# A four-stage graph network on eight cores: a new order on all engines, bias rows padded to 128, and the scores of four heads in one operation

## The chip, the cores and the metric

The kernel runs on the 8 cores of one Trainium2 chip. Each core takes 16 of the 128 batch items and all weights; the cores do not talk to each other. A core has five engines with an instruction queue each, and each queue is worked off strictly in order: TensorE (PE), VectorE (DVE), ScalarE (ACT), GpSimd (POOL) and SyncE (SP, which only issues DMA here). They wait for each other through semaphores. The metric is the device time of the slowest core, in microseconds, median of the runs. One profiled execution gives the trace from which all rows below are read.

## What is computed

The reference, cut to its core (`_layernorm` has no weights here; `L3` has its own, with `g` and `be`):

```python
x = layernorm(x + L0(x, adj))     # causal attention, one head, adj added to the scores
x = layernorm(x + L1(x, adj))     # graph attention, leaky relu of s1 + s2, softmax over the neighbours
x = layernorm(x + L2(x, adj))     # two graph convolutions, then LSTMs
x = layernorm(x + L3(x, adj))     # Chebyshev step, 4-head transformer, MLP

# L2
h = relu(einsum('ts,bsh->bth', adj, x @ Wg0 + bg0))
h = relu(einsum('ts,bsh->bth', adj, h @ Wg1 + bg1))
for p in 1..4:                    # windows of p tokens, an LSTM over each, its last state put back
    last = lstm(h in windows of p);  h[:, p-1::p] = last

# L3
h  = relu(layernorm((2 * L / lam_max - I) @ x @ Wc + bc) * g1 + be1)      # lam_max by eigvalsh
x1 = h + x
scores = q k^T / sqrt(32), masked where adjacency <= 0, for 4 heads of 32
x2 = layernorm(x1 + softmax(scores) v @ Wo + bo)
out = layernorm(x2 + gelu(x2 @ W1 + b1) @ W2 + b2)
```

x is (128, 128, 128): 128 items of 128 tokens with 128 features.

## The kernel before

All data of a core stays in SBUF. The 16 items are worked on in four groups of four items (`GROUP = 4`, tiles of 128 x 512), and in the MLP in eight pairs (`MLP_ITEMS`).

Each step of a stage is a small function (`keys`, `exps`, `t_scores`, ...) that waits for semaphores and issues one to sixteen instructions on one engine. Four tables of words, `TENSOR`, `SCALAR`, `VECTOR` and `GPSIMD`, say in which order each engine takes these steps. `t_scores:3` means: call `scores` of the transformer with index 3. So the order on every queue is written out, stages overlap where the tables put them side by side, and a step that waits holds up all behind it in its queue.

The stages, by the name of their steps:

- **Attention of layers 0 and 1** (`turn_x`, `keys`, `values`, `scores`, `turn_probs`, `mix`), indices 0 to 7: four groups of layer 0, four of layer 1. Beside it run 26 squarings of a matrix for the largest eigenvalue (`squaring`, `sum_diagonal`) and the splitting of the LSTM's weights in a high and a low part (`turn_W`).
- **Graph convolutions** (`spread_1`, `project_1`, `spread_2`, `project_2`), indices 0 to 3 for the groups. `project_1` and `project_2` begin with the bias matmul: 9 rows against 9 rows, which makes a product of two sums of three bf16 parts, `rowsum9` and `bg9` (lines 849 and 871).
- **LSTM cells** (`token_products`, `state_products`, `gates`, `tanh_cell`, `fresh_part`, `kept_part`, `hidden`, `split_*`). Index c = 2k + b: cell k of 11, chain b of 2. Chain 0 holds groups 0 and 1, chain 1 groups 2 and 3. Even indices are chain 0, odd ones chain 1. Matmuls (lines 992 to 994) are 512, 336 or 256 columns wide. The cells of one chain follow each other: products, gates on ScalarE, cell update on VectorE, tanh on ScalarE, `hidden` on VectorE, next products.
- **Transformer** (`t_...`), per group g. `t_project` and `t_out` begin with a bias matmul of 3 rows (`bias_rows`, line 1118). `t_mask:n` (n = 4g + h) puts the mask of head h in PSUM bank h by a 128-row matmul (line 1177), once the exponentials of that head in the group before are done. `t_scores` adds q times k (line 1186), 32 rows per head; one operation takes two heads, so that it has eight indices. Then come `t_max` (VectorE, line 1338), `t_exps` (ScalarE, line 1252), `t_turn_probs`, `t_copy_pT`, `t_mix`.
- **MLP** (`m_...`), per pair of items. `m_down` begins with a bias matmul of 3 rows (line 1464). `m_rstd3`, `m_rstd4` and `m_skip` run on POOL.

A float32 matmul shows as two records of PE in the trace, so a step with four matmuls of 128 columns is "x8".

Of the kernel before, what the change touches and what calls it, by code (L numbers as in the profile page):

```python
# [65 lines left out]
def run(ops, order):  # L66
# [8 lines left out]
    turn_adj:0 turn_qkv:0 sum_squares:0 fuse:0 squaring:0 turn_x:0 sum_diagonal:1 squaring:1 turn_rows:0 keys:0  # L75
    squaring:2 turn_x:1 values:0 sum_diagonal:3 fuse_layer_1:0 squaring:3 scores:0 keys:1 turn_x:2 squaring:4 scores:1
    sum_diagonal:5 values:1 squaring:5 turn_probs:0 squaring:6 keys:2 sum_diagonal:7 turn_x:3 squaring:7 scores:2
    squaring:8 mix:0 turn_probs:1 keys:3 values:2 sum_diagonal:9 mix:1 turn_probs:2 squaring:9 turn_W:0 values:3
    squaring:10 scores:3 turn_x:4 sum_diagonal:11 mix:2 scores:4 values:4 squaring:11 turn_x:5 turn_probs:3 turn_W:1
    squaring:12 mix:3 scores:5 values:5 turn_x:6 sum_diagonal:13 turn_probs:4 turn_W:2 squaring:13 mix:4 squaring:14  # L80
    turn_W:3 scores:6 sum_diagonal:15 turn_probs:5 turn_x:7 squaring:15 turn_W:4 values:6 mix:5 scores:7 spread_1:0
    turn_probs:6 squaring:16 values:7 mix:6 sum_diagonal:17 project_1:0 turn_probs:7 squaring:17 turn_W:5 spread_2:0
    squaring:18 spread_1:1 mix:7 sum_diagonal:19 project_1:1 turn_W:6 spread_2:1 squaring:19 project_2:0 spread_1:2
    squaring:20 project_2:1 project_1:2 token_products:0 sum_diagonal:21 spread_2:2 squaring:21 token_products:2
    squaring:22 project_2:2 sum_diagonal:23 spread_1:3 squaring:23 project_1:3 token_products:4 squaring:24 spread_2:3
    token_products:6 project_2:3 sum_diagonal:25 state_products:6 token_products:1 squaring:25 token_products:3
    rayleigh_product:0 token_products:8 token_products:10 state_products:10 rayleigh_sums:0 token_products:5
    token_products:12 token_products:7 state_products:12 state_products:7 token_products:14 token_products:9
    token_products:16 state_products:16 token_products:11 state_products:11 token_products:18 state_products:18
    token_products:13 state_products:13 token_products:20 state_products:20 t_turn_h:0 token_products:15 t_turn_h:1  # L90
    token_products:17 state_products:17 t_spread:0 token_products:19 t_project:0 state_products:19 token_products:21
    state_products:21 t_turn_x1:0 t_turn_h:2 t_mask:0 t_mask:1 t_mask:2 t_queries:0 t_spread:1 t_keys:0 t_project:1
    t_scores:0 t_mask:3 t_turn_h:3 t_values:0 t_scores:1 t_mask:4 t_turn_x1:1 t_spread:2 t_keys:1 t_queries:1
    t_values:1 t_turn_probs:0 t_project:2 t_mask:5 t_scores:2 t_mask:6 t_turn_probs:1 t_turn_probs:2 t_turn_probs:3
    t_mask:7 t_scores:3 t_mix:0 t_turn_x1:2 t_mask:8 t_mask:9 t_mask:10 t_turn_mixed:0 t_queries:2 t_keys:2 t_spread:3
    t_out:0 t_turn_probs:4 t_project:3 t_turn_probs:5 t_mask:11 t_values:2 t_scores:4 t_turn_probs:6 t_turn_probs:7
    t_scores:5 t_turn_x1:3 t_mix:1 t_mask:12 t_queries:3 t_mask:13 t_turn_mixed:1 t_keys:3 m_turn:0 t_out:1
    t_turn_probs:8 t_mask:14 t_turn_probs:9 t_values:3 t_scores:6 t_mask:15 t_turn_probs:10 t_turn_probs:11 t_scores:7
    t_mix:2 m_turn:1 t_turn_probs:12 t_turn_mixed:2 m_up:0 t_out:2 m_turn:2 t_turn_probs:13 t_turn_probs:14
# [5 lines left out]
    exps:1 copy_xT:3 copy_probT:1 copy_keys:3 exps:2 copy_values:2 normalise_a:0 copy_probT:2 high_W:0 copy_xT:4
    copy_values:3 normalise_a:1 exps:3 copy_xT:5 small_slopes:4 copy_probT:3 high_W:1 copy_values:4 exps:4
    normalise_a:2 small_slopes:5 copy_xT:6 copy_probT:4 high_W:2 exps:5 normalise_a:3 high_W:3 copy_values:5
    small_slopes:6 copy_xT:7 high_W:4 copy_probT:5 exps:6 normalise_a:4 small_slopes:7 copy_values:6 copy_probT:6
    copy_m1:0 copy_values:7 exps:7 copy_probT:7 normalise_a:5 high_W:5 copy_m1:1 high_W:6 normalise_a:6 relu_2:0
# [1564 lines left out]
```

## Time and profile before

| | us |
|---|---|
| three timed runs | 275.1, 276.93, 277.29 |
| median | 276.93 |
| span of the profiled execution, slowest core (core 4) | 274.0 |
| spans of the eight cores | 271.0 to 274.0 |
| mean granted TensorE clock of core 4 | 0.951 |

The span runs from the first to the last instruction on the core. What lies around it is not in the trace; the timed runs are 1.1 to 3.3 us above the span, the median 2.9. The rows below are of core 4. A row of the timeline gives start, length and the number of records merged in it; since matmuls overlap in the pipeline, the cost of one is the distance from its start to the start of the next row, not its length.

### The profile page before, as it was taken

The numbers are of one execution on the slowest core, as the hardware profiler recorded it, in microseconds if no ns is written. First come the engines' busy times: TensorE is split into PE (matmuls) and PEld (weight loads), VectorE is DVE, ScalarE is ACT, GpSimd is POOL, SyncE is SP. The second block draws the span as 40 slices with busy tenths as digits, with TensorE's granted clock in tenths as the row PEclk, the third lists the DMA queues.
The fourth block names the chain that finished last, engine by engine and source line by source line (L and its number), as shares of the span: only waits on it lengthen the run. The fifth ranks groups of instructions, "written<-read, shape, count | busy, mean of one in ns | idle before, by whom it ended". The sixth has DMA issues, their size and how long they took to land.

```text
span 274.0 us, 5055 instructions; the slowest of 8 cores (271.0 to 274.0 us)
## 1 busy us (share of the span) xinstructions
PE 232.8 (85%) x1550; PEld 194.0 (71%) x1550; DVE 205.1 (75%) x696; ACT 157.6 (58%) x431; POOL 72.8 (27%) x141
## 2 busy tenths in 40 slices
PE   2999999999999988959996876989999999998500
PEld 1687888888678767848995765668788797865300
DVE  3456989988976699979896998676657574499962
ACT  1147679884585486575564343478949599242312
POOL 1035323232110002003200531212212021058874
PEclk9999999999999999995998998999999999999955
DMA  5982000000000000000000000000000000000102
GB/s 149 256 229 51 2 4 0 1 4 0 2 0 0 5 0 0 0 0 2 0 2 1 0 0 0 2 1 4 0 2 0 0 4 0 4 0 1 57 20 78
DMA packets 8988, 6.05 MB, mean 22 GB/s; under 512 B 1241, under 2 KB 7938, under 8 KB 8962
## 3 DMA queue, kind: packets, MB, share of 16 engines
q1 hardware_dynamic: 8530, 5.54, 7.8%
q8 instruction: 12, 0.20, 0.3%
q10 hardware_dynamic: 432, 0.20, 0.2%
q14 instruction: 14, 0.11, 0.1%
HBM read 4.67 MB, written 1.05 MB: 21 GB/s over the span
## 4 chain that ended last, share of the span: by engine, by line
PE 62%; DVE 14%; ACT 7%; issue 7%; POOL 6%; DMA 1%; POOLq 0%; ACTq 0%; DVEq 0%
PE bank L992 7%; PE bank L994 6%; PE bank L993 6%; ACT gate L1034 4%; PE bank L1215 3%; PE bank L699 3%; PE bank L532 3%; POOL mlp_rstd L1582 2%; PE bank L663 2%; DVE tr_st L281 2%; PE bank L655 2%; PE bank L648 2%; PE bank L1229 2%; PE bank L852 2%; ACT raw L1252 1%
## 5 line engine op out<-in xcount | busy, mean ns | idle before, releaser
L1034 ACT ACTIVATE gate<-bank,cols 128x512 f32<-128x512 f32 (+2 forms) x78 | 39.8, 564 | 25.4 <-PE bank L994 24.4
L992 PE MATMUL bank<-token_high,W_high 128*128 128x512 f32 (+2 forms) x78 | 28.3, 363 | 6.9 <-DVE token_high L1091 3.2
L994 PE MATMUL bank<-token_low,W_high 128*128 128x512 f32 (+2 forms) x78 | 27.2, 349 | 0.0
L993 PE MATMUL bank<-token_high,W_low 128*128 128x512 f32 (+2 forms) x78 | 27.1, 348 | 0.0
L981 POOL CAST token_high<-H 128x256 fp32r<-128x256 f32 (+2 forms) x12 | 9.2, 774 | 66.4 <-DVE token_low L1096 66.4
L1252 ACT ACTIVATE raw<-bank,tr_top 128x128 f32<-128x128 f32 x64 | 22.6, 391 | 2.7 <-DVE tr_top L1338 1.8
L992 PEld LDWEIGHTS bank<-token_high,W_high 128*128 128x128 f32 x78 | 16.0, 205 | 9.8 <-DVE token_high L1091 5.0
L1409 POOL TENSOR_SCALAR tr_var<-tr_mv 128x4 f32<-128x4 f32 x12 | 3.3, 278 | 61.7 <-DVE tr_mv L289 61.7
L1040 ACT ACTIVATE gate<-cell 128x512 f32<-128x512 f32 (+2 forms) x22 | 11.1, 513 | 10.4 <-DVE cell L1068 7.0
L994 PEld LDWEIGHTS bank<-token_low,W_high 128*128 128x128 f32 x78 | 16.1, 207 | 1.2
L993 PEld LDWEIGHTS bank<-token_high,W_low 128*128 128x128 f32 x78 | 16.1, 207 | 0.9
L992 PE MATMUL bank<-state_high,W_high 128*128 128x256 f32 (+2 forms) x48 | 15.5, 322 | 1.2 <-DVE state_low L1083 1.2
L993 PE MATMUL bank<-state_high,W_low 128*128 128x256 f32 (+2 forms) x48 | 15.1, 314 | 0.0
L994 PE MATMUL bank<-state_low,W_high 128*128 128x256 f32 (+2 forms) x48 | 15.0, 313 | 0.0
L1215 PEld LDWEIGHTS bank<-tr_val,raw 128*128 128x128 f32 x128 | 14.6, 192 | 0.4
L1215 PE MATMUL bank<-tr_val,raw 128*128 128x128 f32 (+3 forms) x128 | 14.8, 274 | 0.0
L1252 ACT ACTIVATION_READ_ACCUMULATOR raw<-bank,tr_top 128x1 f32 x64 | 14.7, 230 | 0.0
L1096 DVE TENSOR_TENSOR token_low<-H,token_high 128x512 fp32r<-128x512 f32 (+2 forms) x22 | 13.8, 634 | 0.2
L1411 POOL TENSOR_TENSOR tr_rstd<-tr_var,half 128x4 f32<-128x4 f32 x12 | 12.9, 1075 | 1.8
L738 ACT ACTIVATE prob<-score,top 128x128 f32<-128x128 f32 x32 | 12.4, 393 | 0.7 <-DVE top L780 0.7
L1582 POOL TENSOR_TENSOR mlp_rstd<-mlp_var,half 128x2 f32<-128x2 f32 x16 | 12.0, 747 | 2.7 <-DVE prob L1529 0.5
L1488 ACT ACTIVATE H<-bank,cols 128x256 f32<-128x256 f32 x16 | 7.1, 476 | 8.1 <-PE bank L1455 8.1
(229 smaller groups left out, 662.6 us busy)
## 6 DMA issues: line engine op xcount, KB each, us to landing
X<-in_x_dram SPq DMA_DIRECT2D x4, 256.0 KB, 4.2
out_dram<-x SPq DMA_DIRECT2D x8, 128.0 KB, 1.8
W<-in_L_gnn_W_dram SPq DMA_DIRECT2D x2, 128.0 KB, 3.2
Wqkv<-in_L_gnn_Wqkv_dram SPq DMA_DIRECT2D x1, 192.0 KB, 2.8
rep<-in_L_gnn_g_dram SPq DMA_DIRECT2D x3, 64.0 KB, 4.3
rep<-in_L_gnn_be_dram SPq DMA_DIRECT2D x3, 64.0 KB, 5.1
bg<-bpart SPq DMA_DIRECT2D x9, 0.5 KB, 1.7
rowsum<-bpart SPq DMA_DIRECT2D x9, 0.2 KB, 1.7
```

The source lines that it names most:

```text
L738: x = nc.scalar.activation(t["prob"][:, b, k, :], t["score"][:, b, k, :], ACT.Exp, bias=t["top"][:, b, k:k + 1], accum_out=t["total"][:, b ...
L981: nc.gpsimd.tensor_copy(view(t["lstm"]["token_high"][k % 2], k, b), tokens(t, k, b)).then_inc(s["token_high"][b], 1)
L992: nc.tensor.matmul(bank(t, k, b, g), W[0], view(high, k, b), start=start, stop=False)
L993: nc.tensor.matmul(bank(t, k, b, g), W[1], view(high, k, b), start=False, stop=False)
L994: return nc.tensor.matmul(bank(t, k, b, g), W[0], view(low, k, b), start=False, stop=stop)
L1034: nc.scalar.activation(view(L["gate"][g], k, b), bank(t, k, b, g), ACT.Tanh if g == G else ACT.Sigmoid, bias=t["cols"][:, q * GATES + g:q ...
L1040: nc.scalar.activation(view(L["gate"][I], k, b), view(L["cell"], k, b), ACT.Tanh).then_inc(s["tanh"][b], 1)
L1096: vec.tensor_tensor(view(L["token_low"][k % 2], k, b), tokens(t, k, b), view(L["token_high"][k % 2], k, b), ALU.subtract) \
L1215: x = nc.tensor.matmul(flat(b_mix)[:, cols], T["probT"][:, h, k, :], flat(T["val"][:, g % 2])[:, cols], start=True, stop=True)
L1252: x = nc.scalar.activation(T["prob"][:, h, k, :], t["psum"][h][:, k, :], ACT.Exp, bias=T["top"][:, h, k:k + 1], accum_out=T["total"][:, h, ...
L1411: nc.gpsimd.tensor_tensor(rs[:, :], var[:, :], t["half"][:, :], ALU.pow).then_inc(s["norms"][n]["rstd_ready"], 1)
L1582: nc.gpsimd.tensor_tensor(rs[:, b, :], var[:, b, :], t["half"][:, 0:PART], ALU.pow).then_inc(norm["rstd_ready"], 1)
```

## The change

Three things change.

1. **Rows of zeros.** `ones3`, `rowsum9`, `bg9` and `bias3` get 128 rows in place of 3 or 9. Three memsets on POOL set the last three to zero at the start, and SP waits for them (`rows_zeroed`) before it loads the bias parts into the first rows. The 24 bias matmuls read 128 rows then.
2. **Four heads in one operation.** `t_scores` has four indices, one for each group, and its loop goes over the four heads for each item. What waited for `scores_done` counts by groups.
3. **A new order** in all four tables.

```diff
-        ones3=sb("ones3", [3, P], BF16), half=sb("half", [P, GROUP]), powhalf=sb("powhalf", [P, 1]),
+        ones3=sb("ones3", [P, P], BF16), half=sb("half", [P, GROUP]), powhalf=sb("powhalf", [P, 1]),
...
-        rowsum9=sb("rowsum9", [9, P], BF16), bg9=sb("bg9", [9, 2, P], BF16), Wg=sb("Wg", [P, 2, P]),
-        cols=sb("cols", [P, 20]), bias3=sb("bias3", [3, 3, P], BF16), Wx=sb("Wx", [P, 5, P]),
+        rowsum9=sb("rowsum9", [P, P], BF16), bg9=sb("bg9", [P, 2, P], BF16), Wg=sb("Wg", [P, 2, P]),
+        cols=sb("cols", [P, 20]), bias3=sb("bias3", [P, 3, P], BF16), Wx=sb("Wx", [P, 5, P]),
...
+    sync.wait_ge(s["rows_zeroed"], 1)
     sync.wait_ge(s["parts_ready"], 3)
...
         nc.gpsimd.memset(t["ones3"][:, :], 1.0).then_inc(s["ident_ready"], 1)
+        nc.gpsimd.memset(t["bias3"][:, :, :], 0.0)
+        nc.gpsimd.memset(t["rowsum9"][:, :], 0.0)
+        nc.gpsimd.memset(t["bg9"][:, :, :], 0.0).then_inc(s["rows_zeroed"], 1)
...
-    def scores(n):
-        g, half = divmod(n, 2)
+    def scores(g):
+
         pe.wait_ge(s["q_copied"], g + 1)
         pe.wait_ge(s["k_copied"], g + 1)
         for k in range(GROUP):
-            for h in (2 * half, 2 * half + 1):
+            for h in range(HEADS):
...
     def copy_q(g):
-        after(act, s["scores_done"], 2 * g)
+        after(act, s["scores_done"], g)
...
     def row_max(n):
         g, h = divmod(n, HEADS)
-        dve.wait_ge(s["scores_done"], g * 2 + h // 2 + 1)
+        dve.wait_ge(s["scores_done"], g + 1)
...
-    t_turn_probs:0 t_turn_probs:1 t_turn_probs:2 t_turn_probs:3 t_mask:7 t_scores:1 t_mix:0 t_turn_x1:2 t_mask:8 t_mask:9
```

The last line stands for the tables; what their words do on the engines is shown at three places. (Line numbers of the changed kernel are 6 higher from line 600 on.)

On PE, from the end of the last LSTM cell to the scores of the first transformer group, the kernel before has these rows (`ident,x` is `t_turn_x1`, `ident,H` `t_turn_h`, `head_mask` a mask, `res,Wx` queries and keys, `lapT` `t_spread`, `bias` with the row behind it `t_project`, `kT,qT` the scores, `Wx,res` the values):

```order
L1151 MATMUL bank<-ident,x 128x128 x4
L1126 MATMUL bank<-ident,H 128x128 x4
L1177 MATMUL bank<-head_mask,identb 128x512 x3
L1158 MATMUL bank<-res,Wx 128x512
L1135 MATMUL bank<-lapT,X 128x128 x4
L1162 MATMUL bank<-res,Wx 128x512
L1118 MATMUL bank<-bias,ones 128x512
L1143 MATMUL bank<-Wx,probT 128x128 x4
L1186 MATMUL bank<-kT,qT 128x128 x8
L1177 MATMUL bank<-head_mask,identb 128x512
L1126 MATMUL bank<-ident,H 128x128 x4
L1169 MATMUL bank<-Wx,res 128x128 x4
```

The changed kernel has, in the same place on PE:

```order
L1157 MATMUL bank<-ident,x 128x128 x4
L1183 MATMUL bank<-head_mask,identb 128x512 x3
L1164 MATMUL bank<-res,Wx 128x512
L1132 MATMUL bank<-ident,H 128x128 x4
L1168 MATMUL bank<-res,Wx 128x512
L1183 MATMUL bank<-head_mask,identb 128x512
L1141 MATMUL bank<-lapT,X 128x128 x4
L1192 MATMUL bank<-kT,qT 128x128 x16
L1124 MATMUL bank<-bias,ones 128x512
L1149 MATMUL bank<-Wx,probT 128x128 x4
L1175 MATMUL bank<-Wx,res 128x128 x4
L1183 MATMUL bank<-head_mask,identb 128x512 x2
```

All four masks and the keys stand ahead of the scores now, `t_project` of group 1 behind them, and the scores are one row of 16 matmuls in place of two of 8.

On DVE, at the last two cells of LSTM chain 1 (`state_low` ends cell 19, `H<-gate` ends cell 21; `tr_rstd,rep` is `t_shift:0`, `x<-res,X` is `t_skip:0`, which makes the input of `t_turn_x1:0`), before:

```order
L1083 TENSOR_TENSOR state_low<-gate,state_high 128x256
L1325 SCALAR_TENSOR_TENSOR res<-res,tr_rstd,rep 128x128 x4
L1058 TENSOR_TENSOR gate<-gate 128x256
L1066 TENSOR_TENSOR gate<-gate,cell 128x256
L1068 TENSOR_TENSOR cell<-gate 128x256
L1332 SCALAR_TENSOR_TENSOR x<-res,X 128x512
L1078 TENSOR_TENSOR H<-gate 128x256
```

and in the changed kernel:

```order
L1089 TENSOR_TENSOR state_low<-gate,state_high 128x256
L1331 SCALAR_TENSOR_TENSOR res<-res,tr_rstd,rep 128x128 x4
L1338 SCALAR_TENSOR_TENSOR x<-res,X 128x512
L1064 TENSOR_TENSOR gate<-gate 128x256
L1072 TENSOR_TENSOR gate<-gate,cell 128x256
L1074 TENSOR_TENSOR cell<-gate 128x256
L1084 TENSOR_TENSOR H<-gate 128x256
```

`t_skip:0` has moved ahead of the three steps of cell 21's update.

On ACT, in the middle of the LSTM (336 columns: chain 0, cells 10 and 12; 512 columns: chain 1, cells 5 and 7; `bank,cols` are gates, `cell` a tanh), before:

```order
L1034 ACTIVATE gate<-bank,cols 128x336 x4
L1034 ACTIVATE gate<-bank,cols 128x512 x3
L1040 ACTIVATE gate<-cell 128x336
L1040 ACTIVATE gate<-cell 128x512
L1034 ACTIVATE gate<-bank,cols 128x336 x4
L1034 ACTIVATE gate<-bank,cols 128x512 x4
```

and in the changed kernel:

```order
L1040 ACTIVATE gate<-bank,cols 128x336 x4
L1046 ACTIVATE gate<-cell 128x336
L1040 ACTIVATE gate<-bank,cols 128x512 x3
L1046 ACTIVATE gate<-cell 128x512
L1040 ACTIVATE gate<-bank,cols 128x336 x4
L1046 ACTIVATE gate<-cell 128x336
```

The tanh of chain 0 goes ahead of the gates of chain 1 at both cells.

## Rows read from the trace of the kernel before

**Rows 1.** The page, the chain that ended last, share of the span by engine.

```profile
PE 62%; DVE 14%; ACT 7%; issue 7%; POOL 6%; DMA 1%; POOLq 0%; ACTq 0%; DVEq 0%
```

**Rows 2.** Busy time by stretch; columns PE, PEld, DVE, ACT, POOL, granted clock, DMA.

```profile
0.00:20.00 20.00, 14.61 (x67) 11.20 (x68) 8.74 (x36) 4.74 (x8) 3.57 (x14) 1.00 0.79 214
20.00:75.00 55.00, 53.46 (x393) 45.48 (x392) 47.16 (x188) 39.73 (x118) 16.68 (x34) 1.00 0.06 9
75.00:96.00 21.00, 20.69 (x106) 16.06 (x106) 14.44 (x33) 12.91 (x21) 2.03 (x3) 1.00 0.01 2
96.00:169.00 73.00, 60.04 (x362) 54.31 (x362) 63.95 (x158) 40.97 (x87) 14.23 (x19) 0.93 0.00 1
169.00:236.00 67.00, 64.99 (x513) 52.73 (x512) 43.17 (x155) 48.31 (x176) 12.16 (x18) 0.98 0.01 2
236.00:274.00 38.00, 19.04 (x117) 14.25 (x116) 27.62 (x130) 10.94 (x25) 24.12 (x54) 0.83 0.10 28
```

**Rows 3.** Timeline of PE, first scores: start, length, line, shapes, records.

```profile
172.57 1.05 PE L1135 MATMUL bank<-lapT,X 128*128 128x128 f32 x8
173.46 1.02 PE L1162 MATMUL bank<-res,Wx 128*128 128x512 f32 x2
174.41 0.38 PE L1118 MATMUL bank<-bias,ones 3*128 3x512 bf16 x1
174.73 1.16 PE L1143 MATMUL bank<-Wx,probT 128*128 128x128 f32 x8
175.82 1.16 PE L1186 MATMUL bank<-kT,qT 32*128 32x128 f32 x16
176.91 0.39 PE L1177 MATMUL bank<-head_mask,identb 128*128 128x512 bf16 x1
177.13 0.60 PE L1126 MATMUL bank<-ident,H 128*128 128x128 f32 x4
```

**Rows 4.** Timeline of PE, a bias matmul of 9 rows in the graph convolution.

```profile
60.63 0.39 PE L849 MATMUL bank<-bg,rowsum 9*128 9x512 bf16 x1
60.94 1.16 PE L852 MATMUL bank<-Wg,keyT 128*128 128x128 f32 x8
61.94 0.62 PE L689 MATMUL bank<-ident,prob 128*128 128x128 f32 x4
```

**Rows 5.** PE's groups by line and shape: the bias matmuls and their counts.

```profile
L1118 PE MATMUL bank<-bias,ones 3*128 3x512 bf16 x8 | 3.1, 384 | 0.0
...
L1464 PE MATMUL bank<-bias,ones 3*128 3x256 bf16 x8 | 2.2, 276 | 0.0
...
L849 PE MATMUL bank<-bg,rowsum 9*128 9x512 bf16 x4 | 1.5, 385 | 0.0
L871 PE MATMUL bank<-rowsum,bg 9*128 9x512 bf16 x4 | 1.5, 384 | 0.0
```

**Rows 6.** Timeline of POOL, one memset at the start.

```profile
1.42 0.20 POOL L366 MEMSET ones<- 128x128 f32 x1
```

**Rows 7.** Timeline of DVE: end of LSTM chain 1, and a row maximum.

```profile
164.81 1.13 DVE L1325 SCALAR_TENSOR_TENSOR res<-res,tr_rstd,rep 128x128 f32<-128x128 f32 x4
...
167.71 0.68 DVE L1332 SCALAR_TENSOR_TENSOR x<-res,X 128x512 f32<-128x512 f32 x1
...
177.15 0.66 DVE L1338 TENSOR_REDUCE tr_top<-bank 128x4 f32<-128x512 f32 x1
```

**Rows 8.** Timeline of PE: two waits, in the LSTM and at its end.

```profile
123.33 0.36 PE L992 MATMUL bank<-token_high,W_high 128*128 128x256 f32 x1 [3.17 <-DVE token_high L1091]
...
168.45 0.92 PE L1151 MATMUL bank<-ident,x 128*128 128x128 f32 x4 [1.81 <-DVE x L1332]
```

**Rows 9.** The chain of waits, 191 to 196 us: exponentials on ACT.

```profile
192.66 2.90 ACT raw L1252 x16
```

**Rows 10.** Timeline of ACT in the middle of the LSTM.

```profile
118.15 2.73 ACT L1034 ACTIVATE gate<-bank,cols 128x512 f32<-128x512 f32 x4 [0.21 <-PE bank L994]
120.78 0.47 ACT L1040 ACTIVATE gate<-cell 128x336 f32<-128x336 f32 x1
```

More of the change, by code:

```diff
@@ L74 @@
 TENSOR = """
[L75 to L99, printed above, removed]
@@ L100 @@
-    t_turn_probs:15 m_turn:3 m_up:1 t_mix:3 m_up:2 m_down:0 m_down:1 t_turn_mixed:3 m_down:2 m_up:3 t_out:3 m_turn:4
-    m_down:3 m_up:4 m_down:4 m_turn:5 m_up:5 m_turn:6 m_down:5 m_up:6 m_turn:7 m_down:6 m_up:7 m_down:7
+    turn_adj:0 turn_qkv:0 sum_squares:0 turn_x:0 fuse:0 squaring:0 turn_x:1 keys:0 sum_diagonal:1 values:0
+    squaring:1 scores:0 squaring:2 keys:1 turn_rows:0 turn_x:2 sum_diagonal:3 scores:1 squaring:3 keys:2 squaring:4
+    fuse_layer_1:0 values:1 sum_diagonal:5 turn_probs:0 squaring:5 scores:2 squaring:6 turn_x:3 mix:0 keys:3
@@ new lines @@
+    state_products:10 token_products:5 token_products:12 state_products:12 token_products:7 state_products:7
+    token_products:14 token_products:9 token_products:16 state_products:16 token_products:11 state_products:11
+    token_products:18 state_products:18 token_products:13 state_products:13 token_products:20 state_products:20
+    token_products:15 t_turn_h:0 t_turn_h:1 token_products:17 state_products:17 t_spread:0 t_project:0
+    token_products:19 state_products:19 token_products:21 state_products:21 t_turn_x1:0 t_mask:0 t_mask:1 t_mask:2
@@ new lines @@
+    t_queries:0 t_turn_h:2 t_keys:0 t_mask:3 t_spread:1 t_scores:0 t_project:1 t_values:0 t_mask:4 t_mask:5
+    t_turn_h:3 t_turn_x1:1 t_queries:1 t_values:1 t_spread:2 t_mask:6 t_keys:1 t_project:2 t_turn_probs:0
+    t_turn_probs:1 t_turn_probs:2 t_turn_probs:3 t_mask:7 t_scores:1 t_mix:0 t_turn_x1:2 t_mask:8 t_mask:9
+    t_spread:3 t_turn_mixed:0 t_queries:2 t_keys:2 t_out:0 t_project:3 t_mask:10 t_values:2 t_mask:11 t_turn_probs:4
+    t_turn_probs:5 t_turn_probs:6 t_turn_probs:7 t_scores:2 t_mix:1 t_turn_x1:3 t_mask:12 t_mask:13 t_turn_mixed:1
@@ L105 @@
[L105 to L109, printed above, removed]
@@ new lines @@
+    normalise_v:6 split_first:0 copy_m2:1 split_low:0 residual:7 stats:7 moments:7 split_first:2 invert_trace:19
+    split_low:2 keep_square:19 fresh_part:0 keep_square:20 add_diagonal:20 hidden:0 normalise_v:7 invert_trace:21
+    fresh_part:2 relu_1:2 hidden:2 keep_square:21 split_first:4 split_low:4 keep_square:22 copy_m2:2 relu_1:3
+    fresh_part:4 add_diagonal:22 copy_m2:3 split_low:6 hidden:4 invert_trace:23 split_first:1 split_low:1
+    split_first:3 split_low:3 fresh_part:6 kept_part:6 keep_square:23 fresh_part:1 keep_square:24 add_diagonal:24
@@ new lines @@
+    kept_part:11 hidden:11 fresh_part:18 kept_part:18 split_low:20 hidden:18 fresh_part:13 kept_part:13 scale_Wq:0
+    hidden:13 split_first:15 fresh_part:20 kept_part:20 split_low:15 hidden:20 split_low:17 fresh_part:15 t_res0:0
+    t_stats0:0 t_moments0:0 split_low:19 hidden:15 t_norm0:0 t_res0:1 fresh_part:17 kept_part:17 t_stats0:1
+    t_moments0:1 hidden:17 t_stats1:0 t_moments1:0 t_scale:0 fresh_part:19 kept_part:19 split_low:21 hidden:19
+    t_shift:0 t_skip:0 fresh_part:21 kept_part:21 hidden:21 t_norm0:1 t_res0:2 t_stats0:2 t_moments0:2 t_max:0
```

127 lines of the change are left out of this document (69 added, 58 removed).

## The prediction

> **What bounds the kernel now.** I read three views, in this order: the chain that ended last, the busy time by stretch, and then timelines of single engines at the places the change touches. The chain of waits gives PE 62% of the span [rows 1], which makes PE the first suspect; the stretches say where that holds [rows 2]. From 20 to 96 us (attention, then graph convolution beside the first LSTM cells) PE is busy 53.46 of 55 and 20.69 of 21 us, so less work for PE there should come through. From 96 to 169 us, the LSTM proper, PE has 60.04 of 73 us and DVE 63.95: nobody is full, and the time is set by two chains of cells that hand over between PE, ACT and DVE. From 169 to 236 us, the transformer, PE is full again (64.99 of 67). From 236 us on PE has half of the time only (19.04 of 38) while POOL has 24.12 and DVE 27.62: the MLP ends as fast as POOL and DVE get the eight pairs of items through their norms.
>
> **Bias matmuls on 128 rows.** A row of the timeline costs the distance to the next start. Eight records of 128 columns in full height take 0.89 us (L1135, 172.57 to 173.46), two of 512 columns should take no more than eight of 128, as the columns are the same in number. So L1162 should have been through at 174.35 or a little before, and the bias matmul L1118 begins at 174.41; from there to its successor are 0.32 us, where the mask's matmul with as many columns in full height takes 0.22 (176.91 to 177.13); and L1143 behind it needs 1.09 for its eight, of which 0.1 is before the scores, again a matmul of fewer rows [rows 3]. Before, in and behind the 3-row matmul that is 0.07, 0.10 and 0.10, together about 0.3 us. The 9-row one shows the same: 0.31 for itself, 1.00 for the eight behind it in place of 0.89 [rows 4]. In 128 rows it should cost what the mask costs, so each of the 24 [rows 5] gives 0.3 us of PE. What counts is where they lie. The eight of the graph convolution (L849, L871) lie before 96 us on a full PE: 8 x 0.3 = 2.4 us. Of the eight L1118, six lie in the transformer's full stretch, the first in the LSTM and the last in the MLP: 6 x 0.3 = 1.8 us. The eight of the MLP (L1464) lie where PE has slack: 0, at best 2.4. The trace shows no 128-row form of these matmuls; the mask's row is nearest, and a bound on the other side is that nothing comes back (0).
>
> The price is three memsets on POOL and a wait on SP. A memset of 128x128 float32 takes 0.20 us there [rows 6], the new ones are bf16, so at most 0.6 us; POOL then waits for DVE's first result anyway, and SP's wait is followed by one for parts that come much later. I take 0; without that cover it would be 0.6.
>
> **Scores of four heads.** Two heads now go in 16 records of 32 rows. From 175.82 to the mask at 176.91 they take 1.09 us [rows 3], of which some 0.1 is again the change of height; 16 records in full height, one after the other, would take 1.78. So two records of different row groups run at once. If four do, the four heads take one such 1.09 in place of two, and each of the four groups saves about 1.1 us: 4.4 us on a full PE. If only two run at once, it saves 0 (the bound on that side). I take 4.4: the pairs overlap without loss, and the four heads write four different banks.
>
> The Trainium skill bears on this size (TensorE: Matmul & The Clock Gate, section "Measured speedup vs the span model"): four row tiles of 32 rows ran 3.07 times as fast as one, not four times. By that figure the eight steps would each be 4/3.07 = 1.3 times as long, an estimate of about 0.27 us more in each group, 1.1 in all, and the forecast would be 270.1. The rows of this case show two tiles at once without loss; four are in no row.
>
> Joining the heads has a price. The masks of a group wait for the exponentials of the group before, head by head; before, the scores of heads 0 and 1 went ahead when two heads were through, and now all wait for the fourth. ACT needs 2.90 us for two heads (16 records are eight activations and eight reads of sums) [rows 9], DVE 0.66 for a maximum [rows 7]. Behind the first scores, PE's new row has `t_project:1` and the values before the masks of heads 0 and 1 of group 1: about 1.1 + 0.9 us and 0.2 for the first mask. The second mask needs 0.66 + 2.90 = 3.6 us. So PE waits 1.4 us there, and `t_turn_h:3` and `t_turn_x1:1`, which open group 1's chain, wait behind it. At the later boundaries `t_mix` and the next group's projections stand between and cover it. I take +1.4; the bounds are 0 and 3 x 2.9 = 8.7, if two heads' exponentials are exposed at all three boundaries.
>
> **The order at the LSTM's end.** PE waits 1.81 us for `t_skip:0` before `t_turn_x1:0` begins at 168.45 [rows 8]. `t_skip:0` (0.68 us) ran at 167.71, behind the update of cell 21, though `t_shift:0` was through at 164.81 + 1.13 = 165.94 [rows 7]. In the new row it comes directly behind it and is through at 166.6, so that `t_turn_x1:0` follows the last LSTM product at once: -1.7 us for the first group's chain to its scores. Cell 21's update then starts some 0.1 us later; that costs nothing as long as group 2's `t_turn_h:2` is not what PE lacks, and the new row puts masks and queries of group 0 ahead of it.
>
> **The order inside the LSTM.** At cells 10 and 12 the tanh of chain 0 goes ahead of chain 1's gates. Before, cell 12's tanh ran at 120.78 behind 2.73 us of gates of the other chain [rows 10], and PE's wait of 3.17 us up to 123.33 [rows 8] ends when chain 0's next tokens are split. But the new row on DVE has chain 1's kept part ahead of these tokens' low part, so that what ACT gives to chain 0, DVE takes back, and chain 1's gates come later by a tanh. I set this at 0. Near the end, DVE takes residual and norm steps of group 0 and 1 between a cell's update and its hidden state; such a step for a group takes about 1.1 us (L1325 [rows 7]), and half of it hides behind the tanh: +1.0 us for two cells of chain 1. The bounds come from the clock: granted 0.93 over this stretch [rows 2], 5 us of 73 are lost to low clock after PE's waits; a shorter wait can give some 3 us of it back, another one takes as much.
>
> **The order at the start.** PE has 5.4 us idle in the first 20 [rows 2]; the new row starts layer 0's scores sooner, with fewer squarings ahead of them, and may fill some of it; but PE needs x and weights from DMA first. I take 0, bounds -3 and +1.
>
> **The sum.** -2.4 - 1.8 - 4.4 + 1.4 - 1.7 + 1.0 = -7.9 us; tail and start 0. The profiled span of 274.0 becomes 266.1. The median of the runs lies 2.9 above that span, which gives 269.0 us.
>
> **The rivals.**
>
> Evacuation bounds the transformer, or only two records run at once: the 4.4 us do not come through. For it: ACT has 48.31 of 67 us there [rows 2], and a group's exponentials take 5.8 us against 2.2 for its scores [rows 9]. Against it: PE is full and the chain goes through it. Time: 269.0 + 4.4 = 273.4. The Trainium skill has this as a rule (TensorEngine Tiling, section "PSUM Bottleneck"): tiling speeds up TensorE but not what empties PSUM, and that may become the bound.
>
> The LSTM swallows the rest: its chains set the time, and one more stretch at low clock costs 3 us, while the new order holds chain 1 by a cell's gates, 2.73 us [rows 10]. That gives 269.0 + 5.7 = 274.7, no difference that shows. For it: PE is not full there; against it: the order differs little in this stretch.
>
> The wait for four heads is exposed: at all three boundaries between groups PE stands for 2.9 us, and the granted clock falls behind each, as behind the wait of 3.17 us, at some 3 us each. This is 3 x 5.9 = 17.7 in place of 1.4: 269.0 + 16.3 = 285.3, slower. It decides from the point at which PE has less than 2.9 us of other work in its row ahead of the next group's masks. Against it stand `t_mix` and the projections there.
>
> **How the numbers follow.** The forecast has 0.62, with a range of its own from 263 to 273; the scores' rival 0.20; the LSTM's 0.13; the exposed wait 0.05. One per cent is 2.8 us, about what a measurement of this kernel can tell from no change. Faster by more than that (below 274.2) are the forecast, most of the scores' rival (0.15) and a little of the LSTM's (0.03): 0.80. Within 1%: 0.05 + 0.09 = 0.14. Slower: 0.06. The range from 263.0 to 276.0 takes in the gain at the start and from the clock below, and the LSTM's rival above.
>
> **What would show it.** In the new profile: bias matmuls 0.22 us apart from their successor and no 0.1 around them; 32 records of scores in about 1.1 us; `t_turn_x1:0` right behind the last LSTM product; the first cell of chain 1 some 2.4 us earlier; from the LSTM's end to the end of the last `t_mix` some 6 to 7 us less; the MLP as long as before. The prediction is wrong if scores take 2 us for a group, if PE stands idle for 2 us or more before masks, or if the LSTM takes 3 us more or less than its 73.

## The result: 262.31 us, and the profile after

Four runs gave a median of 262.31 us (262.01 to 262.72), four of the kernel before on the same chip 277.10: a ratio of 0.9485, 95% interval 0.9443 to 0.9527. On a second chip (e16) it was 262.62, ratio 0.9523 (0.9483 to 0.9563). The forecast was 269.0 and the range ended at 263: the gain is 14.8 us in place of 7.9. The profiled execution's span is 260.2, and its slowest core is core 0 (before: core 4, 274.0).

The chain of the kernel after, to be set beside [rows 1]:

```profile
PE 58%; DVE 21%; issue 7%; ACT 6%; POOL 5%; DMA 1%; POOLq 0%; ACTq 0%; DVEq 0%
```

Busy time by stretch, the same events as cuts as in [rows 2] (start; attention to chain 0's first cell; to chain 1's; LSTM; transformer; MLP):

```profile
0.00:20.00 20.00, 14.96 (x89) 12.30 (x90) 9.72 (x39) 8.20 (x24) 2.68 (x15) 1.00 0.82 217
20.00:64.00 44.00, 43.70 (x347) 39.77 (x345) 41.50 (x168) 33.50 (x99) 17.56 (x33) 1.00 0.06 10
64.00:87.00 23.00, 22.74 (x128) 18.89 (x127) 18.52 (x48) 15.09 (x24) 2.59 (x5) 1.00 0.01 2
87.00:157.00 70.00, 57.88 (x359) 52.78 (x358) 62.24 (x155) 38.77 (x83) 14.39 (x19) 0.95 0.00 1
157.00:224.00 67.00, 62.39 (x519) 50.80 (x519) 46.46 (x160) 49.70 (x179) 12.00 (x18) 0.95 0.01 2
224.00:260.20 36.20, 16.35 (x118) 14.23 (x116) 26.99 (x130) 11.37 (x26) 23.88 (x54) 0.80 0.11 30
```

Against [rows 2] attention is shorter by 11 us, the stretch between the chains' first cells longer by 2, the LSTM shorter by 3, the MLP by 2, and the transformer, where most of the gain was expected, by nothing. Cuts at round times are coarse, so the next table has four stages by events of PE's row, as the mean of the eight cores: **A** from the adjacency's transpose (PE's first work, which waits for its DMA) to the first product of LSTM chain 1, **B** from there to the first transpose of group 0's x1, **C** to the end of the last `t_mix`, **D** to the end. In B and C the cores of one run lie up to 3 us apart, in C wholly and in B mostly in step with their granted clock. The runs come from several chips, on which the kernel before took 275.6 to 277.1 us, so the ratio, and not the time, compares runs of two chips. One timed run each of e3, e5 and e14 fell in a slower state, with a lower granted clock on some cores, and is left out of the times.

```
                                     A     B     C     D    time   ratio to before (95%)
before                              91.8  71.3  67.3  37.8  277.1
after                               82.6  69.9  65.7  36.6  262.31  0.9485 (0.9443-0.9527)
e1  scores as two pairs             82.8  70.3  68.5  36.4  265.68  0.9622 (0.9564-0.9680)
e2  bias in 3 and 9 rows            84.5  70.6  67.1  37.1  267.42  0.9677 (0.9628-0.9725)
e3  before + new order to 15 us     92.0  72.3  66.5  37.5  276.08  0.9983 (0.9947-1.0018)
e4  before + new order to 55 us     87.4  71.2  66.5  37.7  271.12  0.9809 (0.9741-0.9877)
e5  after + old order to 15 us      86.0  70.9  65.7  36.4  267.29  0.9652 (0.9605-0.9700)
e6  after + old order to 55 us      92.4  70.0  65.9  36.5  273.04  0.9865 (0.9822-0.9908)
e7  after, skip put back            82.9  71.9  66.0  36.7  264.32  0.9545 (0.9488-0.9601)
e8  after, old order from C on      82.9  71.0  73.1  36.5  271.40  0.9802 (0.9763-0.9841)
e9  group 1's convolution ahead     82.8  70.6  64.9  36.7  262.92  0.9518 (0.9468-0.9568)
e10 after + 8 fillers               82.7  70.4  63.5  36.4  260.31  0.9442 (0.9416-0.9469)
e11 e8 with the scores in pairs     82.8  71.1  68.1  36.5  265.89  0.9646 (0.9613-0.9680)
e12 before + bias in 128 rows       90.2  71.5  65.1  36.5  270.38  0.9807 (0.9779-0.9834)
e13 before + new order to 30 us     90.5  71.5  66.5  37.5  273.70  0.9918 (0.9886-0.9950)
e14 e10 + fillers in the LSTM       82.4  70.1  63.6  36.4  259.89  0.9408 (0.9376-0.9440)
e15 e9 + both kinds of fillers      82.6  70.1  63.6  36.6  259.81  0.9406 (0.9368-0.9444)
e16 after, second chip              82.5  70.0  66.1  36.6  262.62  0.9523 (0.9483-0.9563)
e17 e10, beside e16                 82.8  70.0  63.6  36.4  260.83  0.9462 (0.9422-0.9503)
```

So A gave 9.2 us, B 1.5, C 1.5 and D 1.1. Three places show why.

**The start.** PE's timeline of the kernel before, where the first scores (L672) begin at 16.98:

```profile
5.71 0.56 PE L424 MATMUL bank<-sums,ones 128*128 128x1 f32 x2
6.98 0.79 PE L413 MATMUL bank<-wT 128*128 128x128 f32 x2 [0.71 <-DVE wT L449]
...
11.36 2.08 PE L655 MATMUL bank<-xT,Gqk 128*128 128x512 f32 x2
...
16.98 1.06 PE L672 MATMUL bank<-xT,keyT 128*128 128x128 f32 x8
```

The same of the kernel after (lines of the code are 6 higher):

```profile
6.36 0.56 PE L430 MATMUL bank<-sums,ones 128*128 128x1 f32 x2 [0.33 <-DVE sums L471]
6.83 1.09 PE L654 MATMUL bank<-ident,X 128*128 128x128 f32 x4
7.71 0.63 PE L419 MATMUL bank<-wT 128*128 128x128 f32 x2
...
9.89 1.09 PE L661 MATMUL bank<-xT,Gqk 128*128 128x512 f32 x2
...
12.15 1.06 PE L678 MATMUL bank<-xT,keyT 128*128 128x128 f32 x8
```

`turn_x:0` now fills the wait for wT, and fewer squarings stand ahead of the first scores. On these two cores the scores come 4.8 us sooner, 5.5 counted from the adjacency's transpose (3.87 and 4.51); in the mean of the eight cores it is 4.5. The keys' product takes 1.09 us here in place of 2.08. The clock column stands at 1.00 for both, so only the lengths show it. But this core is the best of its run: from the product to PE's next record it is 1.87 us on all cores before, and after it is 0.92 on this core and 1.38 to 1.71 on the other seven.

**Small waits that a busy share hides.** PE of the kernel before, at 39 us:

```profile
39.21 0.60 PE L648 MATMUL bank<-ident,X 128*128 128x128 f32 x4
39.65 0.60 PE L689 MATMUL bank<-ident,prob 128*128 128x128 f32 x4
40.57 0.63 PE L604 MATMUL bank<-ident,raw 128*128 128x128 f32 x4 [0.32 <-DVE W_low L621]
```

Four transposes need 0.44 us (39.21 to 39.65). The next four have 0.92 until L604 begins, so 0.48 are waiting, but the profile calls only 0.32 idle; shorter waits have no mark at all, as a matmul's end lies behind its successor's start. So I took every record's distance to the next start, and called what exceeds the median distance of its line and shape waiting (running slowly counts too, and a missing record). In the table the first figure of a pair is work, the second waits; mean of the cores, to the end of A:

```
                                first 11 us    to 55 us       rest of A      A: work + waits
before                          6.3 + 4.8      39.5 + 4.5     33.9 + 2.9     79.7 + 12.1
after                           8.4 + 2.6      42.3 + 1.7     26.5 + 1.2     77.2 +  5.5
e3  before + new order to 15    8.4 + 2.7      37.0 + 7.0     34.2 + 2.9     79.5 + 12.6
e4  before + new order to 55    8.6 + 2.5      41.7 + 2.4     29.0 + 3.4     79.3 +  8.2
e5  after + old order to 15     6.2 + 4.8      41.8 + 2.2     29.6 + 1.4     77.6 +  8.5
e6  after + old order to 55     6.4 + 4.7      39.6 + 4.4     32.0 + 5.5     78.0 + 14.6
e12 before + bias in 128 rows   6.5 + 4.6      39.4 + 4.5     32.7 + 2.5     78.6 + 11.7
e13 before + new order to 30    8.6 + 2.5      38.2 + 5.8     32.7 + 2.9     79.4 + 11.1
```

PE's work up to chain 1 fell by 2.5 us, its waits by 6.6, spread over the whole stage. Which records count as like ones moves single figures by up to 0.8 us; the fall of the waits lies between 5.9 and 7.3.

**The first boundary in the transformer.** PE of the kernel after, to be set beside [rows 3]:

```profile
162.57 1.17 PE L1192 MATMUL bank<-kT,qT 32*128 32x128 f32 x32
163.67 0.39 PE L1124 MATMUL bank<-bias,ones 128*128 128x512 bf16 x1
163.90 1.05 PE L1149 MATMUL bank<-Wx,probT 128*128 128x128 f32 x8
164.79 1.06 PE L1175 MATMUL bank<-Wx,res 128*128 128x128 f32 x8
166.20 0.39 PE L1183 MATMUL bank<-head_mask,identb 128*128 128x512 bf16 x1 [0.36 <-ACT raw L1258]
167.60 0.39 PE L1183 MATMUL bank<-head_mask,identb 128*128 128x512 bf16 x1 [1.01 <-ACT raw L1258]
167.82 0.60 PE L1132 MATMUL bank<-ident,H 128*128 128x128 f32 x4
170.30 1.02 PE L1157 MATMUL bank<-ident,x 128*128 128x128 f32 x4 [1.87 <-DVE x L1338]
172.11 2.05 PE L1164 MATMUL bank<-res,Wx 128*128 128x512 f32 x2 [0.79 <-issue]
173.94 1.92 PE L1175 MATMUL bank<-Wx,res 128*128 128x128 f32 x8
175.65 1.83 PE L1141 MATMUL bank<-lapT,X 128*128 128x128 f32 x8
177.32 0.38 PE L1183 MATMUL bank<-head_mask,identb 128*128 128x512 bf16 x1
```

The 32 scores take 1.10 us (162.57 to 163.67), as 16 did in [rows 3]: four row groups run at once as two do. The bias matmul is 0.23 from its successor, which takes 0.89 for its eight. Both are what was forecast. Then PE waits 1.37 for the exponentials, 1.87 for group 1's x1 and 0.79 for its copy, and the next 18 records take double time until 177: the granted clock is 0.50 from 172 to 177 us, 1.2 in place of 2.4 GHz. The x1 it waits for ends a chain on DVE and POOL, of which three steps of DVE are:

```profile
165.01 0.88 DVE L283 BATCH_NORM_STATS2 tr_st<-bank 128x6 f32<-128x128 f32 x4
...
167.98 1.53 DVE L1331 SCALAR_TENSOR_TENSOR res<-res,tr_rstd,rep 128x128 f32<-128x128 f32 x4 [0.44 <-POOL tr_rstd L1417]
169.55 0.69 DVE L1338 SCALAR_TENSOR_TENSOR x<-res,X 128x512 f32<-128x512 f32 x1
```

From group 1's projection (done at 164.8) to its x1 (170.2) it needs 5.4 us. Before, PE had two scores of 1.09 and the values to do in that time, and still waited 0.8 to 1.0 us for this x1.

### The profile page after: what moved, and what is told of

It is laid out like the page before. It is cut to its first block, busy times and chain, and to the rows that moved or that the text cites. A ratio compares the mean times of both kernels' runs of the same rounds, so it can differ in the third digit from the quotient of the medians.

```text
span 260.2 us, 5055 instructions; the slowest of 8 cores (257.9 to 260.2 us)
## 1 busy us (share of the span) xinstructions
PE 218.0 (84%) x1550; PEld 188.8 (73%) x1550; DVE 205.4 (79%) x696; ACT 156.6 (60%) x431; POOL 73.1 (28%) x144
## 4 chain that ended last, share of the span: by engine, by line
PE 58%; DVE 21%; issue 7%; ACT 6%; POOL 5%; DMA 1%; POOLq 0%; ACTq 0%; DVEq 0%
PE bank L1221 6%; ACT gate L1040 4%; PE bank L998 4%; PE bank L1000 3%; PE bank L999 3%; PE bank L669 3%; PE bank L1211 3%; PE bank L538 2%; PE bank L705 2%; POOL mlp_rstd L1588 2%; PE bank L1141 2%; PE bank L1164 2%; PE bank L1192 2%; PE bank L654 2%; DVE gate L1072 2%
## 5 line engine op out<-in xcount | busy, mean ns | idle before, releaser
L1000 PE MATMUL bank<-token_low,W_high 128*128 128x512 f32 (+2 forms) x78 | 26.6, 341 | 0.0
L1258 ACT ACTIVATION_READ_ACCUMULATOR raw<-bank,tr_top 128x1 f32 x64 | 14.1, 221 | 0.0
L1344 DVE TENSOR_REDUCE tr_top<-bank 128x4 f32<-128x512 f32 x16 | 10.3, 680 | 4.5 <-PE bank L1192 4.5
```

The lines of the kernel that those rows point to most:

```text
L1000: return nc.tensor.matmul(bank(t, k, b, g), W[0], view(low, k, b), start=False, stop=stop)
L1258: x = nc.scalar.activation(T["prob"][:, h, k, :], t["psum"][h][:, k, :], ACT.Exp, bias=T["top"][:, h, k:k + 1], accum_out=T["total"][:, h, ...
L1344: vec.tensor_reduce(T["top"][:, h, :], t["psum"][h][:, :, :], AX, ALU.max, negate=True).then_inc(s["top_ready"], 1)
```

## Experiments

**e1**, four at once undone, the join (one signal for all four heads) kept; the body of the loop is as it was:

```diff
-        for k in range(GROUP):
-            for h in range(HEADS):
+        for k, h in [(k, h) for half in range(2) for k in range(GROUP) for h in (2 * half, 2 * half + 1)]:
```

> The kernel after (262.3 us) with one edit: the 32 score matmuls of a transformer group go in the order of two pairs of heads (16 of heads 0 and 1, then 16 of heads 2 and 3), still behind one join. Theory: only with four row groups in turn do four run at once, so each group's scores take 2.2 us in place of 1.1, PE is full in this stretch, and the time is 262.3 + 4 x 1.1 = 266.7. Rival (the exponentials that follow bound the stretch, so PE's gain is not on the path): 262.3 to 263.4. Lines: 32 records in some 2.1 us.

Measured: C 2.8 us longer, the time 3.4. The theory holds; its price of 4.4 was too high, since the second pair begins while the first is still running. PE of e1:

```profile
163.55 1.72 PE L1191 MATMUL bank<-kT,qT 32*128 32x128 f32 x32
165.20 0.39 PE L1124 MATMUL bank<-bias,ones 128*128 128x512 bf16 x1
```

1.65 us, not 2.2. So less PE work is worth something in this stage.

**e2**, `ones3`, `bias3`, `rowsum9` and `bg9` back in 3 and 9 rows, without memsets and wait:

> The kernel after with the bias rows back in 3 and 9 rows, without the memsets and the wait. Theory: 14 of the 24 lie on a full PE at 0.3 us each: 262.3 + 4.2 = 266.5. Rivals: the eight of the MLP lie on the path too, 262.3 + 6.6 = 268.9; or the bias matmuls give nothing because PE waits for others in between, 262.3 to 263.3.

Measured 267.42, 5.1 more, between the theory's 266.5 and the first rival's 268.9: A +1.9, C +1.4, D +0.4, B +0.7 (less than the cores' spread). **e12** is the other side, the padding alone in the kernel before:

> The kernel before (277 us) with the bias rows in 128 rows with zeros, three memsets and the wait, nothing else. Theory: 14 of the 24 matmuls on the path at 0.3 us, 277.0 - 4.2 = 272.8, of it 2.4 up to the first cell of chain 1. Rivals: the gain in the graph convolution is lost in waits of the old order, 274.9; or it is 0.36 each as the undo showed, 271.9.

Measured 270.38, 5.4 us below the 275.83 of before on that chip: A -1.6, C -2.2, D -1.3. Of the 2.2 the clock has a part: in C, one minus the granted clock, times the length, is a loss of 1.7 us on six of the eight cores of the kernel before and on two of e12. On the cores without it C goes from 66.2 to 64.8, which is 1.4, as in e2. The MLP's eight are worth something too, which the sum had at 0: 1.3 in the old order, 0.4 in the new one (D of e2).

**e3, e13, e4**: the kernel before with the new order up to about 15, 30 and 55 us (PE through `scores:1`, `scores:3` and `squaring:17`; ACT and DVE through what these need), the rest in the old order. The first rows of e3:

```diff
-    turn_adj:0 turn_qkv:0 sum_squares:0 fuse:0 squaring:0 turn_x:0 sum_diagonal:1 squaring:1 turn_rows:0 keys:0
-    squaring:2 turn_x:1 values:0 sum_diagonal:3 fuse_layer_1:0 squaring:3 scores:0 keys:1 turn_x:2 squaring:4 scores:1
+    turn_adj:0 turn_qkv:0 sum_squares:0 turn_x:0 fuse:0 squaring:0 turn_x:1 keys:0 sum_diagonal:1 values:0 squaring:1
+    scores:0 squaring:2 keys:1 turn_rows:0 turn_x:2 sum_diagonal:3 scores:1 fuse_layer_1:0 squaring:3 squaring:4
```

> The kernel before (277.1 us) with the new order of PE, ACT and DVE for the first 15 us alone (PE up to the second scores), everything behind it in the old order, with 3- and 9-row biases and two-head scores. Theory A (the missed gain is made in these first 15 us, where PE is kept at work while it waits for weights, and reaches full rate sooner): the first scores start 4.8 us sooner, most of it reaches the first cell, 277.1 - 4.8 = 272.3. Theory B (it is made between 15 and 60 us, by fewer waits in the attention layers): 276 to 277. Rival C (the new order of the start makes no difference; the new program's other edits moved the first cell): 277.

> The kernel before with the new order of PE, ACT and DVE up to the end of the attention layers (some 55 us), the rest as before, 3- and 9-row biases, two-head scores. Theory: the new order up to here gives 7 us of the 14.8, so 277.1 - 7 = 270. With theory A of the run before it, equal to that run within 1.5 us; with theory B 270 against 277; with rival C 277 for both.

> The kernel before with the new order up to some 30 us (PE up to the fourth scores), the rest in the old order. The new order of the first 15 us alone gave 0 here, and PE waited 2.7 us for the diagonals of the squarings behind them. Theory (the squarings that the new start puts off piled up at the splice; 15 us further they are spread out): most of the 2.7 us of the first 15 us comes through, 276.0 - 2.5 = 273.5, first cell of chain 1 89.3 us behind the adjacency's transpose in place of 91.8. Rival (nothing comes through until the attention layers are through, because ACT and DVE set the pace from 15 to 55 us): 276.0, 91.8.

Measured: A 92.0, 90.5 and 87.4 against 91.8. Theory A falls: what 15 us gain, 2.1 us of waits, is lost right behind, because the squarings put off now stand in a row and wait for DVE. PE of e3:

```profile
18.75 0.39 PE L532 MATMUL bank<-power 128*128 128x128 f32 x2
19.65 0.49 PE L532 MATMUL bank<-power 128*128 128x128 f32 x2 [0.51 <-DVE power L557]
21.27 0.38 PE L526 MATMUL bank<-diag,ones 128*128 128x1 f32 x2 [1.13 <-DVE diag L564]
...
25.58 0.38 PE L526 MATMUL bank<-diag,ones 128*128 128x1 f32 x2 [0.85 <-DVE diag L564]
```

At 30 us 1.3 of the expected 2.5 come through in A (new waits at this splice take a part; the time fell by 2.5, but 0.8 of that is in C, which e3 has as well), at 55 us 4.4 of the expected 7 (5.1 in the time). That it is the spreading of such steps over the whole stage that pays is argued from these rows; no run moves the squarings alone.

**e5 and e6**, the reverse: the kernel after with the old order up to 15 and to 55 us.

> The kernel after (262.3 us) with the old order among the operations of the first 15 us (up to the second scores), all else of the new program kept. In the mean over the cores, the old order reached that point 2.7 us later than the new one. Theory B2 (the new start helps when the squarings it puts off are spread out behind it, as they are here): 262.3 + 2.7 = 265.0, from the transpose of the adjacency to the first cell of chain 1 85.3 us in place of 82.6. Rival (the start has no share at all, as the new start before the old order gave nothing): 262.3, 82.6.

> The kernel after with the old order up to the end of the attention layers (some 55 us), the rest new. Theory (the new order there is worth 4.4 us by itself, and the order behind it in the graph convolution 2.8 more that stay): 262.3 + 4.4 = 266.7, first cell of chain 1 at 87.0 behind the adjacency's transpose. Rival (the two only work together, since the graph convolution's gain comes from engines that the attention layers leave idle): 262.3 + 7.2 = 269.5, at 89.8.

Measured: A 86.0 (+3.4; 2.7 expected, theory B2; the time rose by 5.0, as B is 1.0 longer too, which is within the cores' spread) and 92.4 (+9.8; more than even the rival's 7.2). In e6 part of it is the splice itself. PE's waits of e6 from 15 to 86 us (total, number, longest):

```profile
PE bank L607 <- DVE W_low L624: 2.5, 2, 2.2
PE bank L702 <- ACT probT L748: 0.3, 1, 0.3
```

So the stage's parts don't add: a piece of one order before the other makes waits that neither has. What each part is worth alone isn't settled; what the whole is worth is (e12 to after).

**e7**, `t_skip:0` back behind `kept_part:21`:

```diff
-    hidden:19 t_shift:0 t_skip:0 fresh_part:21 kept_part:21 hidden:21 t_norm0:1 t_res0:2 t_stats0:2 t_moments0:2
+    hidden:19 t_shift:0 fresh_part:21 kept_part:21 t_skip:0 hidden:21 t_norm0:1 t_res0:2 t_stats0:2 t_moments0:2
```

> The kernel after with one step of VectorE put back: the first group's skip behind the last cell's kept part, as in the kernel before. Theory: the transpose of the first group's x1 waits for it again, 262.3 + 1.6 = 263.9, and from chain 1's first cell to this transpose 71.5 us in place of 69.9. Rival (the scores of the group wait for the later masks and keys anyway): 262.3.

Measured 264.32, B +2.1: the theory, which had 1.6.

**e8**, all engines in the old order from the first x1 on, scores joined where the second pair stood; **e11**, the same with two pairs and their own signals.

> The kernel after up to the end of the LSTM; from there on the old order of all engines, with the scores of a group joined at the place where its second pair stood. There a group's graph convolution goes ahead of the scores and the second mask behind the next group's transpose. Theory (in the new order PE waits 3.2 us for the norm chain of group 1 and then runs 5 us at half rate, which ate the gain of the scores): the transformer gets 2 us shorter than the new order's 65.7, the MLP 0.7 longer: 261.0. Rival (the join itself costs this, wherever it stands): 262.3 to 263.5.

> The kernel after up to the end of the LSTM, from there on the old order of all engines with the scores in two pairs of heads, each with its own signal; bias rows in 128 rows. Theory (the four-head scores and the new order behind the LSTM together gave nothing: PE's work fell by some 6 us, its waits at the first boundary rose by as much): from the transpose of group 0's x1 to the end of the last mix 65.9 us, as the new order's 65.7; the MLP 0.7 longer; 263.0. Rival (four-head scores gave their 2.8 us, which two at once lost): 265.5 to 266.

Measured: e8 271.40 with C at 73.1, 7 us worse than the new order. My theory falls: in the old order the join costs more, not less (5.0 us of C against e11). PE of e8, behind its scores:

```profile
168.15 1.17 PE L1189 MATMUL bank<-kT,qT 32*128 32x128 f32 x32
171.68 0.39 PE L1180 MATMUL bank<-head_mask,identb 128*128 128x512 bf16 x1 [2.36 <-ACT raw L1255]
173.07 0.71 PE L1154 MATMUL bank<-ident,x 128*128 128x128 f32 x4 [1.00 <-DVE x L1335]
```

e11 gave 265.89, the rival's number: joined scores and new order are worth 3.6 us against it. But PE of e11 waits 1.6 us for the last cell's hidden state, as the old order turns group 2 ahead of the masks, which the faster end of the LSTM no longer allows. Without that wait they are worth some 2; and e12, the old order undisturbed, has C at 65.1, below the new order's 65.7. That the scores' part of the change gained anything in C isn't shown for the kernel as it is. With the clock kept there is a gain: C is 63.5 in e10, the next run, and 64.8 on the cores of e12 that lose nothing to the clock, so four heads, join and new order together give 1.3 us then.

**e10**, eight matmuls whose result is overwritten, in the wait for group 1's x1:

```diff
-        pe.wait_ge(s["x1_ready"], g + 1)
         after(pe, s["k_copied"], g)
         after(pe, s["pT_copied"], (g - 1) * HEADS)
+        for k in range(8 if g == 1 else 0):
+            nc.tensor.matmul(b_x1T[:, :, :], t["identb"][:, :], over(t["head_mask"][:, :]), start=True, stop=True)
+        pe.wait_ge(s["x1_ready"], g + 1)
```

> The kernel after with eight more mask matmuls (0.22 us each, 1.76 in all, their result is overwritten by what follows) in PE's row in the 2.0 us in which it waits for group 1's x1. Theory (behind that wait PE runs some 5 us at half the rate, L1164 2.05 us in place of 1.02, because it stood): the products behind it stay at full rate, the stretch is 2.5 us shorter, 262.3 - 2.5 = 259.8. Rival 1 (the half rate has to do with the load of all engines, not with this wait): 262.3. Rival 2 (the work behind it waits for ACT's exponentials, so a faster PE only waits there): 261.5 to 262.3.

and with the kernel after on one chip:

> The kernel after itself, on the same chip as the next run. Both theories: 262.3 within 1.

> The kernel with eight fillers ahead of group 1's x1, on the same chip as the run before it. Theory (the half rate behind the wait costs some 2.2 us): 2.0 to 2.5 us less than the run before it. Rival (what was seen is the difference of two chips): equal within 0.5.

Measured 260.31, and 260.83 against 262.62 on one chip: 1.8 us less, C 2.2 and 2.5 shorter in the mean of the cores. PE of e17, the same records as at 170 to 177 us above:

```profile
169.27 1.89 PE L1156 MATMUL bank<-head_mask,identb 128*128 128x512 bf16 x8
171.29 0.66 PE L1159 MATMUL bank<-ident,x 128*128 128x128 f32 x4
172.74 1.10 PE L1166 MATMUL bank<-res,Wx 128*128 128x512 f32 x2 [0.79 <-issue]
173.68 1.05 PE L1177 MATMUL bank<-Wx,res 128*128 128x128 f32 x8
```

The stretch from 169 to 180 us of e16 and then of e17; the granted clock is the third figure from the end:

```profile
169.00:180.00 11.00, 8.66 (x37) 6.60 (x38) 6.69 (x24) 5.55 (x21) 3.21 (x5) 0.69 0.00 1
```

```profile
169.00:180.00 11.00, 10.07 (x67) 7.10 (x69) 9.25 (x36) 7.11 (x26) 4.34 (x8) 1.00 0.01 1
```

So the half rate came from PE's standing still there, and it was on the path.

**e9**, `t_spread:1` and `t_project:1` ahead of group 0's scores, `t_mask:5` behind `t_turn_x1:1`; **e14**, fillers ahead of cells 14, 9 and 21 (9, 4 and 8); **e15**, both, with five fillers ahead of group 1's x1.

> The kernel after with group 1's graph convolution ahead of the first scores: its product with the Laplacian directly behind the transpose of group 2's states, its copy ahead of the keys' copy, its projection ahead of the scores, VectorE's statistics of it ahead of the first maximum, and the second mask behind the transpose of group 1's x1. Theory (group 1's norm chain, from its projection to its skip, is what PE waits for at the first boundary): this transpose starts 1.3 us sooner, 169.0 in place of 170.3, and the time is 262.3 - 1.3 = 261.0; if the stretch at half rate behind it also goes, 258.5. Rival (the exponentials, which now start 0.9 us later, set the time): 263.2.

> The kernel with eight fillers at the first boundary of the transformer (260.3 us) with fillers in three waits of the LSTM too: nine mask matmuls of 0.22 us ahead of cell 14's products (2.1 us of wait), four ahead of cell 9's (1.1), eight ahead of cell 21's (1.8); what follows overwrites their result. Theory (the rate falls behind these waits, and the products at half rate are on the chain of cells): the granted clock is 1.00 over the LSTM, and some 2.5 us of the 70 come back, 257.8. Rival 1 (the cells' chain hides it, PE only waits longer): 260.3. Rival 2 (the fillers come late and hold up products): 261 to 262.

> The kernel with group 1's graph convolution ahead of the first scores, with the LSTM's fillers of the run before it and five mask matmuls (1.1 us) in the wait for group 1's x1. Without fillers that order ran at half rate behind the wait on some cores and gave 262.9 on the slowest, with cores from 257.4 to 262.6. Theory: with the rate kept, all cores end as the fast ones did, and the first boundary is as short as in the run before: 257 to 258. Rival (the order itself costs 1 us in waits for the states' norm): 258.8.

Measured: e9 262.92, the rival's time and no difference from after that a measurement shows; its cores span 257.4 to 262.6, and the slowest stood for a mask, for x1, and for a norm ahead of the product with the Laplacian, and ran at half rate behind. e14: B unchanged, so the theory of 2.5 us falls. The clock stays up behind the filled waits and falls elsewhere, as three stretches of e14's slowest core show:

```profile
117.00:127.00 10.00, 10.00 (x74) 9.95 (x75) 9.85 (x20) 6.04 (x14) 3.19 (x4) 1.00 0.00 0
...
137.00:147.00 10.00, 8.75 (x40) 8.41 (x41) 7.26 (x23) 2.77 (x8) 3.36 (x4) 0.50 0.00 0
147.00:157.00 10.00, 9.35 (x70) 7.75 (x70) 9.51 (x37) 3.79 (x10) 4.67 (x7) 1.00 0.01 2
```

On the other seven cores the middle one has 0.66 to 0.85. The slowest core of the kernel after had 0.89, 1.00 and 0.83 there, and three of its cores 0.66 in the middle. Whether a clock of 1.00 throughout would shorten the LSTM stays open. e15 is the fastest kernel seen, 259.81, not told apart from e14 (259.89) or e10 by its interval; the 257 to 258 of its theory did not come, nor the 258.8 of its rival.

## Why the prediction was wrong, step by step

**The order at the start** is the step that failed: "I take 0, bounds -3 and +1". From the padding alone (e12) to the kernel after A falls by 7.6 us, outside those bounds: waits from 11.7 to 5.5 us, 1.4 of work, a part of which (`squaring:24`, `sum_diagonal:25`) moved behind chain 1's first cell. The error lies one step earlier: from a PE busy for 53.46 of 55 us [rows 2] I took it that only less work can help there, and so gave the new order no term beyond 20 us. Between 11 us behind the first transpose and chain 1 the old order held 7.4 us of waits in pieces of mostly under 0.5. The weight loads in the same rows were a hint: PEld has 45.48 of 55 us before, 39.77 of 44 after. How the 7.6 us divide among the parts of the stage stays open (e3 to e6).

**Bias matmuls**: the mechanism holds; the sizes were off. By e12: graph convolution -1.6 (forecast -2.4), transformer -1.4 on cores that lose nothing to the clock (-1.8), MLP -1.3 (0, at best -2.4; 0.4 by e2); the time says -5.4 in all against -4.2. The memsets took 0.94 us on POOL where at most 0.6 was put; PE's first work still waits for its DMA, not for them.

**Scores**: 1.10 us for 32 records, as forecast, so 4.4 us less work for PE; the term of 4.4 on the path failed. By stage C, from e12 to after, scores, join and order are +0.7 us where -4.4 + 1.4 stood, and -1.3 at full clock (e10). The wait for the join was 1.37 us at the first boundary (0.36 and 1.01; the forecast had all of it at the second mask) and none at the others, as forecast. What the sum lacked is behind it: 1.87 and 0.79 us for group 1's x1 and its copy, and the half rate, 2.2 us by e10. The first rival had this outcome by another mechanism: mostly not emptying PSUM but a chain of norms on DVE and POOL. By the figure of the Trainium skill for 512 columns (TensorE: Matmul & The Clock Gate, "Measured speedup vs the span model") a group's scores would be an estimated 0.27 us longer; 1.10 against 1.09 doesn't show that here, and the measurement decides.

**The LSTM's end**: -1.7 for `t_skip:0` held (e7: 2.1). PE after:

```profile
157.18 0.28 PE L1000 MATMUL bank<-state_low,W_high 128*128 128x256 f32 x1
157.30 0.60 PE L1157 MATMUL bank<-ident,x 128*128 128x128 f32 x4
```

x1 follows the last product at once; before it waited 1.81 [rows 8]. Of the +1.0 for norm steps between the cells at most 0.6 shows (B as a whole is -1.5, less e7's 2.1). The second rival, an LSTM that swallows the gain, didn't occur.

**The exposed wait**, the third rival, is not in the new order, but in e8 it is: the same joined scores in the old order wait 2.36 us at a mask, and C is 7 us longer. The joined scores need the new order around them.

**The sum** missed by 6.9 us of a gain of 14.8: 7.6 too little at the start and 1.3 in the MLP, against 3.7 too much in the transformer, so that errors of both signs cancelled in part; the rest are the smaller terms above, and 1.5 us by which the medians fell more than the four stages (13.3).

## What to carry to other kernels

A busy share near 100% doesn't say that an engine has no waits: compare each record's distance to the next start with what its shape needs, and a full stage may hold a tenth of waiting that an order can remove. Work saved on one engine is worth only what stands ready behind it: look for the longest chain on the other engines that this work covered. And test an order whole, as half of one before half of another shows the seam.
